# Retrieval stage: output and turned scores in the key sums' banks, grids multiplied out per half

## The diff under test

The turned scores go to banks 2 and 3 and the output to bank 0, both otherwise the scores' own. `scores(g, 0)` therefore waits for the add of output `g - 2`; the embedding products wait for the masks alone. `products` is done for each half (23 of 45 rows) with the buffer of the exponentials doubled. GpSimd weights three heads in each half (it was four and three) and VectorE five (four and five). In TensorE's order six of the eight accumulations come after the next half's first two scores and before its third; none stands between the later scores. `best_pairs` moves in between VectorE's multiplies, with its eight additions made one, and the copy of the turned scores moves on ScalarE ahead of the silus.

```diff
-    POOLS, DVES = ((0, 1, 2, 3), (0, 1, 2)), ((6, 7, 4, 5), (6, 7, 3, 4, 5))
-    keyexp = k.sb("l3_keyexp", [P, len(HP), KK])
+    POOLS, DVES = (0, 1, 2), (6, 7, 3, 4, 5)
+    keyexp = [k.sb(f"l3_keyexp{i}", [P, len(HP), KK]) for i in range(2)]
...
     def scores_of(g, h):
-        at = (6 * g + h) % 2 * 1024
+        at = h % 2 * 1024
...
         def z_scores(g):
                 if g:
                     pe.wait_ge(w_done, K_NH * g)
-                if g >= 2:
-                    pe.wait_ge(o_used, g - 1)
-                if e == 0:
-                    pe.wait_ge(lo_ready, 2 * (t + 1))
...
         def turn_sims(t):
                 if t:
-                    pe.wait_ge(w_done, 2 * K_NH * t)
-                if t:
-                    pe.wait_ge(o_used, 2 * t - 2)
+                    pe.wait_ge(e_done, NE * 2 * t)
...
         def scores(g, h):
-                if h % 4 == 0:
-                    pe.wait_ge(lo_ready, 2 * t + h // 4 + 1)
+                if h < 2:
+                    pe.wait_ge(lo_ready, 2 * t + h + 1)
+                if h == 0 and g >= 2:
+                    pe.wait_ge(o_used, g - 1)
...
         def output(g):
                 pe.wait_ge(accT_ready, g + 1)
-                pe.wait_ge(w_done, K_NH * min(g + 2, NG))
-                if g % 2 == 0 and g + 2 < NG:
-                    pe.wait_ge(lo_ready, g + 4)
-                if g == NG - 1:
+                if g + 1 < NG:
+                    pe.wait_ge(e_done, NE * (g + 1) + NE - 1)
+                else:
                     pe.wait_ge(o_used, g)
...
             for g in range(NG):
                 for h in HE[2:]:
                     scores(g, h)
-                    if g and h + 3 < K_NH:
-                        accumulate(K_NH * (g - 1) + h + 3)
                 if e == 1 and t + 1 < NT:
                     turn_sims(t + 1)
                 if g:
                     output(g - 1)
-                for h in range(3):
-                    accumulate(K_NH * g + h)
+                accumulate(K_NH * g)
+                accumulate(K_NH * g + 1)
                 if g + 1 < NG:
                     z_scores(g + 1)
                     scores(g + 1, 0)
                     scores(g + 1, 1)
-                for h in range(3, 5 if g + 1 < NG else K_NH):
-                    accumulate(K_NH * g + h)
+                for i in range(2, K_NH):
+                    accumulate(K_NH * g + i)
...
         # VectorE
-                for h in DVES[e]:
+                for h in DVES:
                     weighted(g, h)
                     if h == 7 and e == 1 and t + 1 < NT:
                         low_parts(t + 1)
+                        best_pairs(t + 1)
                 if g:
                     add(g - 1)
                 if t + 1 < NT:
-                    best_keys(t + 1) if e == 0 else best_pairs(t + 1)
+                    best_keys(t + 1) if e == 0 else rounding(t + 1)
...
         # GpSimd
-            products(0)
             for g in range(NG):
-                t, e = divmod(g, 2)
-                for h in POOLS[e]:
+                products(g)
+                for h in POOLS:
                     u = u_of(g, h)
                     pool.wait_ge(w_done, K_NH * g + h + 1)
                     nc.gpsimd.tensor_tensor(u, u, p_of(g, h), ALU.mult).then_inc(u_pool, 1)
-                if e == 1 and t + 1 < NT:
-                    products(t + 1)
...
         # ScalarE
                 for h in HE:
                     exponentials(g, h)
-                    if h == 4 and g:
+                    if h == 1 and g:
                         turned(g - 1)
-                for i, h in enumerate(POOLS[e] + DVES[e]):
-                    if i == 1 and e == 1 and t + 1 < NT:
-                        high_parts(t + 1)
+                if e == 1 and t + 1 < NT:
+                    high_parts(t + 1)
+                for h in POOLS + DVES:
                     silus(g, h)
```

More of the change, by code:

```diff
@@ L1128, in l3 @@
     slots = [t[:, at + 1024 * i:at + 1024 * (i + 1)]
-             for t, at, n in ((k.WA, 0, 10), (k.SC, 5760, 2), (k.WB, 11008, 6), (k.WB, 0, 4), (flat(k.ctx), 0, 2)) for i in range(n)]
+             for t, at, n in ((k.WA, 0, 10), (k.SC, 5760, 2), (k.WB, 11008, 6), (k.WB, 0, 2), (flat(k.ctx), 0, 2)) for i in range(n)]
     grid, simT = k.grid, k.simT
     HE, HP = range(6), range(6, K_NH)
-    pt, ut = slots[0:len(HE)], slots[len(HE) + 4:]
-    pw = [k.WA[:, 1024 * (6 + 2 * i):1024 * (8 + 2 * i)] for i in range(len(HP))]
+    NE = len(HE)
+    pt, ut = slots[0:NE], slots[NE:]
+    ROWS = 23
+    pw = [k.WB[:, 2784 + 1040 * i:2784 + 1040 * i + ROWS * K_NK] for i in range(len(HP))]
     NS = len(ut)
@@ L1150, in l3 @@
     NG = 2 * NT
-    POOLS, DVES = ((0, 1, 2, 3), (0, 1, 2)), ((6, 7, 4, 5), (6, 7, 3, 4, 5))
-    keyexp = k.sb("l3_keyexp", [P, len(HP), KK])
+    POOLS, DVES = (0, 1, 2), (6, 7, 3, 4, 5)
+    keyexp = [k.sb(f"l3_keyexp{i}", [P, len(HP), KK]) for i in range(2)]
     def wait_weighted(eng, g, h):
-        t, e = divmod(g, 2)
-        if h in POOLS[e]:
-            eng.wait_ge(u_pool, 7 * t + 4 * e + POOLS[e].index(h) + 1)
+        if h in POOLS:
+            eng.wait_ge(u_pool, len(POOLS) * g + POOLS.index(h) + 1)
         else:
-            eng.wait_ge(u_dve, 9 * t + 4 * e + DVES[e].index(h) + 1)
+            eng.wait_ge(u_dve, len(DVES) * g + DVES.index(h) + 1)
     def place(g, h):
-        return K_NH * g + (POOLS[g % 2] + DVES[g % 2]).index(h)
+        return K_NH * g + (POOLS + DVES).index(h)
     def u_of(g, h):
@@ L1168, in p_of @@
     def p_of(g, h):
-        c0 = 1024 * (g % 2)
+        c0 = (1024 - (K_NK - ROWS) * K_NK) * (g % 2)
         return pw[h - 6][:, c0:c0 + WID[g % 2]] if h in HP else pt[h][:, 0:WID[g % 2]]
     def scores_of(g, h):
-        at = (6 * g + h) % 2 * 1024
+        at = h % 2 * 1024
         return k.psum[:, at:at + WID[g % 2]]
@@ L1234, in turn_sims @@
                 if t:
-                    pe.wait_ge(w_done, 2 * K_NH * t)
-                if t:
-                    pe.wait_ge(o_used, 2 * t - 2)
+                    pe.wait_ge(e_done, NE * 2 * t)
                 for j in range(2):
                     for h in range(4):
-                        last = nc.tensor.transpose(bank[6 + j][0:KK, h * P:(h + 1) * P], sim[:, t, 4 * j + h, :], k.ident[:])
+                        last = nc.tensor.transpose(bank[2 + j][0:KK, h * P:(h + 1) * P], sim[:, t, 4 * j + h, :], k.ident[:])
                     last.then_inc(turned_full, 1)
@@ L1245, in scores @@
                 t, e = divmod(g, 2)
-                n = 6 * g + h
-                if h % 4 == 0:
-                    pe.wait_ge(lo_ready, 2 * t + h // 4 + 1)
+                n = NE * g + h
+                if h < 2:
+                    pe.wait_ge(lo_ready, 2 * t + h + 1)
+                if h == 0 and g >= 2:
+                    pe.wait_ge(o_used, g - 1)
                 if n >= 2:
@@ L1281, in output @@
                     m = min(P, WID[e] - c * P)
-                    last = nc.tensor.matmul(bank[6][:, 0:D], accT[g % 2][0:m, c, :], v["up_e"][0:m, HC * e + c, :],
+                    last = nc.tensor.matmul(bank[0][:, 0:D], accT[g % 2][0:m, c, :], v["up_e"][0:m, HC * e + c, :],
                                             start=(c == 0), stop=(c == HC - 1))
@@ L1325, in best_keys @@
                 chain.done(last)
-                if t:
-                    dve.wait_ge(prod_ready, len(HP) * t)
+                if t >= 2:
+                    dve.wait_ge(prod_ready, 2 * len(HP) * (t - 1))
                 for i in range(2):
                     keys = slice(i * K_NK, (i + 1) * K_NK)
-                    last = nc.vector.tensor_tensor(keyexp[:, :, keys], sim[:, t, 6:K_NH, keys],
+                    last = nc.vector.tensor_tensor(keyexp[t % 2][:, :, keys], sim[:, t, 6:K_NH, keys],
                                                    top[:, K_NH * i + 6:K_NH * (i + 1), 0:1].to_broadcast([P, len(HP), K_NK]),
@@ L1335, in best_pairs @@
             def best_pairs(t):
[L1336 to L1339, removed]
+                pairs = [P, K_NH, K_TOP, K_TOP]
+                last = nc.vector.tensor_tensor(combos, top[:, 0:K_NH, :].unsqueeze(3).to_broadcast(pairs),
+                                               top[:, K_NH:NH2, :].unsqueeze(2).to_broadcast(pairs), ALU.add)
                 nc.vector.scalar_tensor_tensor(tabs, top[:, :, 0], -1.0, top[:, :, 0], ALU.mult, ALU.max)
@@ L1347, in best_pairs, with rounding @@
                                         ALU.subtract).then_inc(top_ready, 1)
+            def rounding(t):
                 chain.done(nc.vector.tensor_tensor(slack[:, t, :], tabs[:, 0:K_NH], tabs[:, K_NH:NH2], ALU.add))
@@ L1365, in low_parts @@
                     dve.wait_ge(hi_ready, 2 * t + j + 1)
-                    nc.vector.tensor_tensor(simT[1][0:KK, cols], bank[6 + j][0:KK, :], simT[0][0:KK, cols].bitcast(F32),
+                    nc.vector.tensor_tensor(simT[1][0:KK, cols], bank[2 + j][0:KK, :], simT[0][0:KK, cols].bitcast(F32),
```

(27 more changed lines are left out.)

## What the kernel has to compute

```python
def _L1_ffn_ref(...):             # 8 heads, 45 x 45 = 2025 experts, 8 kept per head
    h = silu(hidden_states @ W_up.T + b_up) @ W_down.T + b_down
    q = (h @ W_q.T).reshape(b, t, 2, 8, 64).transpose(2, 0, 1, 3, 4)
    sim = einsum('pbthn,hkpn->pbthk', q, keys)      # 45 scores per half key and head
    scores, idx = top_k(sim, 8)
    all_scores = scores[0][..., :, None] + scores[1][..., None, :]
    sc, pk = top_k(all_scores.reshape(..., 64), 8)
    z = einsum('btd,bthkd->bthk', h, down_embed[indices])
    z = silu(z * softmax(sc))
    out = einsum('bthk,bthkd->btd', z, up_embed[indices])
```

## The kernel as it stood

| | |
|---|---|
| median of 3 runs | 2012.54 us |
| profiled execution: its time, its span | 2012.61 us, 2010.8 us |
| TensorE / VectorE / ScalarE / GpSimd busy, whole span | 86% / 63% / 47% / 34% |
| the same from 686 to 1118 us, the retrieval loop (432 us) | 332.4 / 338.6 / 306.4 / 194.6 us |
| granted TensorE clock there | 0.87 |
| VectorE, one add of the output to the next of the same half | 731.53 to 785.58, so 54.05 us for one tile |
| TensorE, the first two score groups of a half | 733.43 to 735.67 us |
| GpSimd, two full product grids, VectorE not multiplying / multiplying | 7.19 / 8.97 us |

### Profiler output for the unedited kernel

How to read it: one execution, slowest core, us unless ns; L and a number is a source line. 1 busy time by engine, 2 the same in 40 slices (tenths; PEclk the granted TensorE clock), 3 DMA queues, 4 the chain that set the end, 5 groups by cost and what they waited for, 6 DMA issues and landing times. The chain is left out here.

```text
span 2010.8 us, 24500 instructions
## 1 busy us (share of the span) xinstructions
PE 1720.9 (86%) x8667; PEld 1304.5 (65%) x8667; DVE 1262.1 (63%) x2665; ACT 940.3 (47%) x1599; POOL 676.1 (34%) x485
## 2 busy tenths in 40 slices
PE   6995988999988877877777779939999399999998
PEld 3654645666654466666666356628888189999998
DVE  3556457677652488788777355574554776666666
ACT  2442244555543576667777222222221156666664
POOL 3620000000001355444443222015553066666664
PEclk8997999999988888888888889959999589999999
DMA  3003010000001000000000400000000311111000
GB/s 120 1 1 141 0 50 1 1 1 1 1 1 63 0 0 1 1 0 1 1 0 1 199 0 1 1 0 1 1 1 1 107 48 48 48 48 48 17 1 22
DMA packets 16185, 49.24 MB, mean 24 GB/s; under 512 B 3640, under 2 KB 4544, under 8 KB 14016
## 3 DMA queue, kind: packets, MB, share of 16 engines
q1 hardware_dynamic: 16064, 47.68, 6.7%
HBM read 46.62 MB, written 1.05 MB: 24 GB/s over the span
## 5 line engine op out<-in xcount | busy, mean ns | idle before, releaser
L2242 DVE SCALAR_TENSOR_TENSOR x_sb<-bank,SC_late_sb,x_sb 128x256 f32<-128x256 f32 x512 | 206.3, 477 | 128.8 <-PE bank L2173 128.8
L2278 POOL TENSOR_TENSOR l_a_lo_sb<-SC_late_sb,l_a_hi_sb 128x512 fp32r<-128x512 f32 x136 | 177.5, 1307 | 63.9 <-ACT SC_late_sb L2263 63.9
L1417 POOL MEMSET ctx_sb<- 90x2048 f32 x1 | 1.8, 1803 | 495.5 <-POOLq L820 495.5
L2173 PE MATMUL bank<-l_w_hi_sb,l_a_hi_sb 128*128 128x256 f32 x544 | 153.7, 282 | 1.1 <-DVE x_sb L2237 1.1
L2173 PE MATMUL bank<-l_w_hi_sb,l_a_lo_sb 128*128 128x256 f32 x544 | 153.9, 283 | 0.0
L2173 PE MATMUL bank<-l_w_lo_sb,l_a_hi_sb 128*128 128x256 f32 x544 | 153.9, 283 | 0.0
L2258 ACT ACTIVATE SC_late_sb<-bank 128x512 f32<-128x512 f32 x136 | 80.2, 590 | 143.1 <-PE bank L2159 143.1
L1377 DVE SCALAR_TENSOR_TENSOR WB_sb<-WA_sb,l_thr_sb,bank 128x1024 f32<-128x1024 f32 (+1 forms) x90 | 111.3, 1267 | 49.1 <-ACT WA_sb L1482 35.2
L1440 POOL TENSOR_TENSOR WB_sb<-WB_sb,WA_sb 128x1024 f32<-128x1024 f32 (+1 forms) x40 | 93.4, 2360 | 127.4 <-DVE WB_sb L1377 127.4
L1482 ACT ACTIVATE WA_sb<-bank,l_negm_sb 128x1024 f32<-128x1024 f32 (+1 forms) x96 | 104.3, 1106 | 65.0 <-PE bank L1254 64.8
L1282 PE MATMUL bank<-WB_sb,xn_sb 128*128 128x256 f32 (+1 forms) x256 | 87.6, 516 | 52.9 <-DVE WB_sb L1377 25.6
(11 more groups left out here) (406 smaller groups left out, 4546.8 us busy)
## 6 DMA issues: line engine op xcount, KB each, us to landing
WA_late_sb<-experts SPq DMA_DIRECT2D x68, 256.0 KB, 2.6
WB_sb<-l_gu SPq DMA_DIRECT2D x1, 5632.0 KB, 19.8
WB_sb<-l_dn SPq DMA_DIRECT2D x1, 3072.0 KB, 26.7
ctx_sb<-ctx SPq DMA_DIRECT2D x2, 1024.0 KB, 4.9
WB_sb<-l_w SPq DMA_DIRECT2D x2, 1024.0 KB
WA_sb<-l_wq SPq DMA_DIRECT2D x1, 2048.0 KB, 12.0
WA_sb<-l_wo SPq DMA_DIRECT2D x1, 2048.0 KB, 17.5
WB_sb<-l_up_e SPq DMA_DIRECT2D x1, 2048.0 KB, 9.8
```

The source lines that it names most:

```text
L2173: last = nc.tensor.matmul(bank[4 + u % 4][:, m * D:(m + 1) * D], aT[a][:, i % R_AHEAD, t * P:(t + 1) * P], wt[b][:, i % R_SPLIT, D:2 * D], ...
L2242: last = nc.vector.scalar_tensor_tensor(k.x[:, t, :], src[:, m * D:(m + 1) * D], route[:, t, i - R_SHC:i - R_SHC + 1], k.x[:, t, :], ALU.m ...
L2278: nc.gpsimd.tensor_tensor(aT[1][:, i % R_AHEAD, ts], sq[:, g % 4, :], aT[0][:, i % R_AHEAD, ts].bitcast(F32), ALU.subtract).then_inc(a_lo_ ...
```

## Timing with the edit

New time over old: 1.0107, so slower.

The changed kernel takes 2033.66 us (2033.65 to 2035.08, 3 runs) against 2012.54 us: 1.0107 times as long, 95% interval 1.0084 to 1.013, 21.1 us more. The span of the profiled execution is 2031.5 us (2010.8 before). From first mask to last output the loop is longer by more than that, 26.8 us: the first mask starts at 683.97 us (688.61 before), the last add of an output at 1139.65 us (1117.50 before).

A forecast was written before the change was run, and what follows sets the result against it. The prediction took the alternating path of VectorE's masks and multiplies, the add, and TensorE's scores and accumulations as the bound: +2.2 us per tile (+18 us), perhaps +16 us for the lower clock; 2042 us expected, between 2008 and 2068.

The forecast's parts named there:

- 1.9 off the stretch from the multiplies' end to the end of the next masks: Per tile, both halves together: 17.7 us in either half, against 17.5 us into a first and 19.8 into a second before.
- The collision is moved and not removed: VectorE's multiplies against GpSimd's half grids: 9.5 us in a first half, about 11.6 in a second, 4.1 us more per tile.
- About 5.5 us per tile were lost to the collision before: Second half, kernel before: beside GpSimd's grids two VectorE multiplies take 5.75 us, against 1.16 for one in a first half.
- Add to last mask takes 17.7 us at full clock: Either half: add 0.5, two scores 2.2, accumulations 5.2, third score 1.2, exponential 1.1, six masks 7.4 us.
- the lower clock adds 1 us per half: TensorE's chain after idling, begun at the lower clock: perhaps 1 us more per half, +16 us in sixteen.
- the 7 us or more: TensorE's idle time before the chain of scores and accumulations, claimed as 7 us or more.
- The six accumulations between the second and third score are the cost: On TensorE, behind the add: six accumulations now stand between second and third score and cost 5.2 us at 0.87 each.
- The other side: Half grids slip between masks and low parts, taking 5.9 us from each tile: about 1999 us; faster by over 0.2%: 0.19.

## Looking back

### Why the direction and the range were right, and which terms were off

**The outcome and its main cause.** The kernel became 21 us slower (2012.5 to 2033.7). The main cause is that VectorE's multiplies collide with GpSimd's product grids in every half now, and that nothing hides the collision any more. The seven tiles behind the first became 4.6 us longer each (53.5 to 58.1 us), 32 us in all, and the loop's beginning and end gave 10 us back. With most of the grids left out, a tile of the changed kernel takes 53.3 us and the kernel 1997.3 us, 36 us less; the same omission takes only 6 us from the kernel before (2012.5 to 2006.4; a tile of 53.2 us). So the price of the grids rose by about 30 us, more than the 21 us by which the kernel got slower; without them the changed kernel is the faster one by 9 us, near what its loop's ends gave back. A fifth multiply of VectorE in each first half belongs to the same path: giving that head back to GpSimd saved 10 us (2024.0 us). These savings are not parts of one sum, and no run has two of the edits together. Nor was the old placing of the grids tried in the changed kernel; they were only left out. Leaving them out also takes work from GpSimd itself, but it idled 3 to 10 us before most of its stretches in the changed kernel, so its own time is most likely not what was saved.

**Where the 4.6 us per tile stand.** 2.5 us are longer multiplies. The other 2.1 us lie between the end of the multiplies and the end of the next masks: the change saves 1.2 us there, as VectorE no longer waits for the output, and loses 3.3, as TensorE now idles before the first score and then does two scores and six accumulations partly at its lower clock. With extra matmuls keeping TensorE at full clock before a first half's scores, that half's masks ended 2.7 us sooner, and the kernel took 2018.9 us, 15 us less.

**Why freeing TensorE gave no time.** In the kernel before, VectorE's multiplies and TensorE's output ran side by side and ended within 0.7 to 3.6 us of each other, with three accumulations still to do behind a second half's output; the bank waits that the change removes were one of two paths of nearly equal length. The other still ends in the add, and the first score now waits for the add because the output sits in the scores' own bank. TensorE waited 90.6 us for it in 14 waits (6.4 us before) and then worked off six accumulations while VectorE stood still 5 to 6.7 us. With those six moved into the idle time, and nothing else changed, the kernel took 1974.6 us: 59 us less, and 39 us under the kernel before (2013.2 us beside it). Part of the 59 us is the clock, which stayed higher with the gap filled (0.93 against 0.85 granted). The order of the accumulations behind the first scores is a small cost beside this: putting them back in the old order saved 3 us, or 11 us if only the stretches from add to masks are counted. That they stand behind the add at all is what kept the idle time from being used. The same move in the kernel before cost 24 us (2037.1), because there TensorE had no idle time behind its output.

**Point by point.** The forecast was 2042 us, between 2008 and 2068; its own terms add up to 2012.5 + 34 = 2046.5. That the total came so near is in part luck. It put 4.1 us per tile on the multiplies, took 1.9 off the stretch from the multiplies' end to the end of the next masks and added 2 for the clock, 4.2 in all. Measured were 2.5 and 2.1, 4.6 in all: two errors that nearly cancel. A third, the loop's ends, went the other way.

- *The collision is moved and not removed; the multiplies grow by 4.1 us per tile.* Right in mechanism, too large in the mean. In five of the seven tiles a first half's multiplies took 9.2 us (9.5 said, 4.6 before); a second's took 11.2 (11.6 said, 12.5 before), except in the last tile, where no grids follow and they took 5.6 us in both kernels. That is 3.3 us more for a tile that has both. In the other two GpSimd lost instead: VectorE's five multiplies took 5.8 us, and both grids 8.10 us in place of 5.66. The Trainium skill, page "SBUF — State Buffer", section "Who interferes with whom", says that a VectorE operation with two inputs in SBUF contends with a GpSimd operation that reads SBUF. The traces agree: the multiplies are stretched, and masks, whose second tensor is in PSUM, kept their 1.3 us each. The same section says that the order of issue decides who blocks; no run here shows it, since the first grid started 0.14 us after the end of the multiply that released it in the one outcome and 0.15 us in the other.
- *About 5.5 us per tile were lost to the collision before.* The stretch was there (the multiplies were 4.8 us shorter per tile without most of the grids), but as a cost it was misread: the whole kernel gained 6 us, under 1 us per tile, since TensorE's output was nearly as late. The prediction took the old price as paid in full. This did no harm to its sum, which only counts by how much VectorE's intervals become longer.
- *Add to last mask takes 17.7 us at full clock, and the lower clock adds 1 us per half.* The chain was named rightly: add, two scores, six accumulations, third score, six masks. At full clock it took 17.1 us, measured with TensorE kept busy ahead. In the changed kernel it took 19.8 us in the mean. So the clock term is the one that was mis-sized: 2.7 us in a first half where 1 was said. The two scores and six accumulations ran partly at the lower of the two levels (granted clock 0.78 over 846 to 858 us), after 5.76 us without work. The idle time before them was 3.7 to 7.2 us, not always the 7 us or more that the prediction said.
- *The six accumulations between the second and third score are the cost.* Half right. Their standing behind the add is worth 59 us; their standing together before the third score is worth 3 us, at most some 11.
- *Nothing was said of the loop's ends.* Term left out: the first mask came 4.6 us sooner, as the first embedding products no longer wait for the low parts, and VectorE's wait for the last output fell from 11.3 to 6.9 us. The prediction's terms came to 18 + 16 = 34 us; the seven tiles gave 32 and the ends took 10 back, near the 21 us measured.
- *The other side: grids slip and cost VectorE nothing, 1999 us.* That was the right lever: with most grids gone the kernel took 1997.3 us. It slipped so in only two of the seven tiles, and there the first half's grids alone.

### What to carry to other kernels

Where two engines take turns, find out for each wait how late the other path is before counting it: grids that stretched VectorE's multiplies by about 5 us per tile cost under 1 us per tile while TensorE's output ended nearly as late, and 36 us in all once that path was shortened. After a wait is removed, look at where the freed engine now idles and what is queued behind the next wait; work that depends on nothing there belongs ahead of it. The same reordering gave 59 us in one kernel and cost 24 us in the other, so it has to be chosen from the idle time of that kernel's own trace.

### What the chip showed that was not expected

Which engine loses a collision changed from tile to tile in one execution. GpSimd's two half grids, started at the same point of the tile, and the last of VectorE's multiplies beside the second:

```profile
807.88 5.66 POOL L1427 TENSOR_TENSOR WB_sb<-l_keyexp_sb 128x1035 f32<-128x1035 f32 x2 [4.80 <-DVE WA_sb L1377]
...
866.71 8.10 POOL L1427 TENSOR_TENSOR WB_sb<-l_keyexp_sb 128x1035 f32<-128x1035 f32 x2 [4.79 <-DVE WA_sb L1377]
```

```profile
868.75 2.36 DVE L1377 TENSOR_TENSOR WB_sb<-WB_sb,WA_sb 128x1024 f32<-128x1024 f32 x2
871.02 0.42 DVE L1382 TENSOR_TENSOR x_sb<-x_sb,bank 128x256 f32<-128x256 f32 x1
```

Beside the first, VectorE's multiplies took 9.2 us; beside the second, 5.7 us, and the tile was 3 us shorter (56.5 against 59.6 us, from one first multiply of a first half on GpSimd to the next). Of the eight first halves GpSimd lost in three (grids of 8.09, 8.10 and 8.10 us). What decides it was not tried.
